# A graph-attention kernel on 8 cores: weight pieces per head, counted on one semaphore, and new orders in the first half

### What does this kernel compute?

```python
h = relu(layernorm(x));  deg = adj.sum(1)
x = x + deg[:, None] * (h @ Wi.T + b) + adj @ (h @ Wj.T)        # first layer, 256 nodes x 256 features
h = relu(layernorm(x))
Wh = einsum('bnf,hfo->bhno', h, W_heads)                         # 4 heads, second layer
f1, f2 = Wh . a[:, :O], Wh . a[:, O:]
e = leaky(f1[:, :, None] + f2[:, None, :]);  attn = softmax(where(adj > 0, e, -1e9))
h = elu(attn @ Wh), heads side by side                           # 256 x 1024
out = elu(the same attention once more, one head, W_out, a_out)
y = relu(out @ w1 + b1) @ w2 + b2 + out
x = x + layernorm(y) * gamma + beta
```

### Which lines change?

The weights of the heads and of the second layer are rounded and subtracted in four pieces of 128x512, one per head, and the low parts are counted on one semaphore each, where there was one semaphore per piece. The order lists of all four computing engines are rewritten, mostly for batches 0 and 1, with other PSUM banks. Some pieces change the engine: the rounding of the adjacency matrix goes from VectorE to ScalarE, the conversion of its second half from ScalarE to VectorE, and several `normalise`, `ht_high` and `affine_2` steps change places.

```diff
-        WO_CHUNKS, WV_CHUNKS = 2, 2
+        WO_CHUNKS, WV_CHUNKS = H, H
-        wv_lo, wo_lo = [sem(f"wv_lo_done{j}") for j in range(WV_CHUNKS)], [sem(f"wo_lo_done{j}") for j in range(WO_CHUNKS)]
+        wv_lo, wo_lo = sem("wv_lo_done"), sem("wo_lo_done")
...
 TensorE, features(c, b):
-                for j in sorted({h * WV_CHUNKS // H for h in heads_of_chunk(c)}):
-                    pe.wait_ge(wv_lo[j], 1)
+                pe.wait_ge(wv_lo, heads_of_chunk(c)[-1] + 1)
...
 TensorE, order:
             gathered(0)
-            pe.wait_ge(degrees, 2)
             turn_h1(0)
+            spread_bias()
             spread_a(0)
-            spread_bias()
             own_products(0)
             neighbour_products(0)
+            gathered(1)
+            turn_h1(1)
+            pe.wait_ge(x1_ready, 1)
             spread_a(1)
-            pe.wait_ge(deg_b_ready, 2)
-            gathered(1)
-            pe.wait_ge(x1_ready, 1)
-            turn_h1(1)
+            pe.wait_ge(degrees, 2)
             spread_a(2)
             own_products(1)
+            pe.wait_ge(columns1_ready, 1)
+            spread_a(3)
             neighbour_products(1)
+            pe.wait_ge(columns1_ready, 2)
+            gathered(2)
+            pe.wait_ge(columns1_ready, 3)
             turn_h2(0)
-            spread_a(3)
-            gathered(2)
-            pe.wait_ge(columns1_ready, 1)
+            pe.wait_ge(columns1_ready, 4)
+            turn_h1(2)
+            pe.wait_ge(deg_b_ready, 2)
+            features(1, 0)
             features(2, 0)
-            pe.wait_ge(columns1_ready, 2)
-            turn_h1(2)
-            pe.wait_ge(x1_ready, 2)
-            features(1, 0)
             features(0, 0)
...
 ScalarE, order:
             own_scaled(1)
             wv_high(0)
+            h1t_high(1)
+            aht_high(1)
+            wv_high(1)
+            wij_high(1)
             affine_1(2, 0)
-            h1t_high(1)
             affine_1(2, 1)
-            aht_high(1)
+            wv_high(2)
             h1_high(2)
-            wv_high(1)
+            own_scaled(2)
             affine_2(0, 1)
             affine_2(0, 0)
-            own_scaled(2)
+            wv_high(3)
             h2t_high(0)
...
 GpSimd, order:
             rstd_1(3)
+            wv_low(0)
             rstd_2(0)
-            wv_low(0)
-            h1_low(2)
             wv_low(1)
             wij_low(1)
+            h1_low(2)
+            wv_low(2)
+            rstd_1(4)
+            wv_low(3)
```

More of the change, by code:

```diff
@@ L123, in gnn_block_kernel @@
         BANK_BIAS = 3
[L124 to L137, removed]
+        BANK_SPREAD = [4, 5, 0, 4]
+        BANK_H1T = [2, 7, 4, 7]
+        BANK_AH = [1, 6, 5, 6]
+        BANK_X1 = [5, 1, 4, 5]
+        BANK_H2T = [0, 5, 6, 3]
+        BANK_L2 = [0, 4, 6, 4]
+        BANK_OT = [0, 5, 3, 0, 0]
+        BANK_FF = [3, 0, 6, 3, 7]
+        BANK_Y = [4, 6, 1, 0, 2]
+        BANK_WH = [[0, 2, 6, 0], [2, 0, 0, 2], [6, 4, 6, 0]]
+        BANK_ROWS = [[6, 4, 2, 2], [7, 7, 5, 6], [5, 1, 0, 2]]
+        BANK_PT = [[7, 4, 2, 1, 0], [6, 3, 2, 4, 0], [5, 3, 6, 2, 0], [6, 3, 7, 3, 0], [3, 7, 3, 7, 3]]
+        BANK_PV = [[7, 4, 7, 5, 0], [4, 2, 3, 4, 0], [5, 2, 2, 0, 0], [6, 5, 6, 1, 0], [2, 5, 7, 4, 5]]
+        HEAD_ORDER = [[3, 1, 2, 0], [3, 1, 2, 0], [1, 2, 3, 0], [0, 3, 2, 1]]
         def tiles(k):
@@ L435, in _ @@
             wo_low(0)
-            normalise(3, 0)
             wo_low(1)
+            wo_low(2)
+            normalise(0, 0)
+            wo_low(3)
             rstd_2(2)
+            w1_low()
+            x1_plus_beta(0)
             rstd_2(3)
             normalise(1, 1)
+            normalise(2, 1)
             normalise(3, 1)
-            normalise(2, 1)
+            pt_low(2, 1)
             x1_plus_beta(1)
-            w1_low()
-            pt_low(2, 1)
+            normalise(0, 2)
+            w2_low()
             x1_plus_beta(2)
-            w2_low()
-            normalise(0, 2)
             ht_low(2, 1)
-            normalise(2, 2)
             out_plus_b2(0)
@@ L454, in _ @@
             ht_low(0, 2)
+            normalise(1, 3)
+            normalise(2, 3)
+            normalise(0, 3)
             out_plus_b2(1)
-            normalise(0, 3)
-            hidden_low(1)
             pt_low(4, 2)
@@ L798, in _ @@
             turn_p(2, 1)
+            pe.wait_ge(pt_lo[0], 2)
+            head_out(0, 1)
             pe.wait_ge(z_ready[1], 3)
-            head_out(0, 1)
             rows_of(2, 0)
+            pe.wait_ge(pt_hi[2], 2)
+            turn_p(3, 1)
             pe.wait_ge(hh_ready[1], 2)
-            turn_p(3, 1)
             head_out(2, 1)
@@ L1141, in _ @@
             wv_high(0)
+            h1t_high(1)
+            aht_high(1)
+            wv_high(1)
+            wij_high(1)
             affine_1(2, 0)
-            h1t_high(1)
             affine_1(2, 1)
-            aht_high(1)
+            wv_high(2)
             h1_high(2)
-            wv_high(1)
+            own_scaled(2)
             affine_2(0, 1)
             affine_2(0, 0)
-            own_scaled(2)
+            wv_high(3)
             h2t_high(0)
-            wij_high(1)
+            aht_high(2)
+            h1t_high(2)
+            w1_high()
             wo_high(0)
             wo_high(1)
-            aht_high(2)
-            h1t_high(2)
+            wo_high(2)
+            affine_1(3, 0)
+            wo_high(3)
             features_high(2, 0)
-            features_high(1, 0)
[L1159 to L1166, removed]
+            affine_2(1, 0)
+            affine_1(3, 1)
+            affine_2(1, 1)
+            features_high(0, 0)
+            h1_high_x(3)
+            own_scaled(3)
+            features_high(1, 0)
+            leaky(0, 0)
+            h2t_high(1)
+            leaky(2, 0)
+            h1t_high(3)
+            leaky(3, 0)
             leaky(1, 0)
-            h2t_high(1)
-            leaky(0, 0)
-            leaky(3, 0)
             aht_high(3)
-            h1t_high(3)
-            leaky(2, 0)
             probs(1, 0)
@@ L1179, in _ @@
             normalise(2, 0)
-            w2_high()
+            normalise(3, 0)
             pt_high(2, 0)
-            normalise(0, 0)
             elu_exp(1, 0)
             pt_high(3, 0)
+            leaky(3, 1)
             pt_high(0, 0)
-            leaky(2, 1)
             elu_exp(2, 0)
             features_high(1, 1)
-            affine_2(2, 0)
-            leaky(3, 1)
-            leaky(1, 1)
[L1192 to L1195, removed]
-            probs(2, 1)
[L1197 to L1205, removed]
+            ht_high(1, 0)
+            elu_exp(3, 0)
+            affine_2(2, 1)
+            leaky(0, 1)
+            features_high(0, 1)
+            elu_exp(0, 0)
+            leaky(2, 1)
+            h2t_high(2)
+            features_high(2, 1)
+            leaky(1, 1)
+            probs(1, 1)
+            probs(3, 1)
+            probs(0, 1)
+            ht_high(0, 0)
+            pt_high(1, 1)
+            probs(2, 1)
+            affine_2(3, 1)
             pt_high(0, 1)
+            w2_high()
             leaky(1, 2)
@@ L1209, in _ @@
             pt_high_kept(2, 1)
-            features2_high(0)
             elu_exp(0, 1)
             pt_high(3, 1)
+            leaky(0, 2)
             features_high(0, 2)
+            ht_high(1, 1)
+            elu_exp(3, 1)
+            elu_exp(2, 1)
             probs(1, 2)
-            elu_exp(2, 1)
-            elu_exp(3, 1)
+            features_high(1, 2)
             leaky(4, 0)
+            probs(4, 0)
+            h2t_high(3)
             probs(0, 2)
[L1219 to L1224, removed]
             pt_high(1, 2)
@@ L1485, in masked @@
                 if u == 0:
-                    for j in range(WV_CHUNKS):
-                        dve.wait_ge(wv_lo[j], 1)
+                    dve.wait_ge(wv_lo, WV_CHUNKS)
                 dve.wait_ge(rows_psum[k], b + 1)
@@ L1546, in elu_max @@
                 if b == 0:
-                    for j in range(WO_CHUNKS):
-                        dve.wait_ge(wo_lo[j], 1)
+                    dve.wait_ge(wo_lo, WO_CHUNKS)
                     dve.wait_ge(columns2_ready, COLUMNS2)
@@ L1708, in _ @@
             h1t_low(3)
+            aht_low(3)
+            keep_f12(1)
+            inverse(1, 0)
+            first_residual(2)
             features_low(0, 0)
-            aht_low(3)
-            inverse(1, 0)
-            keep_f12(1)
-            first_residual(2)
+            inverse(2, 0)
             first_residual(3)
-            inverse(2, 0)
             masked(0, 1)
+            pt_low(1, 0)
             inverse(3, 0)
-            pt_low(1, 0)
             inverse(0, 0)
@@ L1723, in _ @@
             pt_low(3, 0)
+            elu_max(1, 0)
             pt_low(0, 0)
+            elu_max(2, 0)
+            features_low(1, 1)
+            layer2_columns_high()
             shift_2(2)
-            elu_max(1, 0)
-            affine_2(2, 1)
-            layer2_columns_high()
-            ht_high(1, 0)
```

(56 more changed lines are left out.)

106 lines of the change are left out of this document (50 added, 56 removed).

### Where does the old version spend its time?

The page is one execution under the profiler, slowest core; times in us unless marked ns, Lnnn a source line. Parts: engine busy times, 40 slices in busy tenths (PEclk is TensorE's granted clock), DMA queues, the critical chain, the costliest instruction groups (busy, mean ns, idle before and its releaser), DMA issues.

```text
span 143.7 us, 3293 instructions; the slowest of 8 cores (142.8 to 143.7 us)
## 1 busy us (share of the span) xinstructions
PE 136.5 (95%) x1016; PEld 128.7 (90%) x1016; DVE 120.7 (84%) x405; ACT 112.1 (78%) x268; POOL 55.8 (39%) x56
## 2 busy tenths in 40 slices
PE   6999799999999999999999999999999999999970
PEld 2478589999999999999999999999999999978950
DVE  2448899999989998998998499899976979666983
ACT  4574799699998999999999995999969883068210
POOL 2333999708269303497602224300361070320121
PEclk9999999999999999999999999999999999999996
DMA  5889984000000000000000000000200000000122
GB/s 98 189 231 276 286 245 108 2 0 0 5 0 2 0 5 0 2 0 0 5 2 2 0 5 0 0 2 5 68 7 0 5 0 0 0 5 28 45 73 73
DMA packets 6722, 6.37 MB, mean 44 GB/s; under 512 B 817, under 2 KB 6578, under 8 KB 6706
## 3 DMA queue, kind: packets, MB, share of 16 engines
q1 hardware_dynamic: 6706, 6.17, 16.0%
HBM read 5.12 MB, written 1.05 MB: 43 GB/s over the span
## 4 chain that ended last, share of the span: by engine, by line
PE 83%; DMA 6%; SPq 4%; issue 1%; ACT 1%; DVE 1%; POOLq 1%; POOL 0%; ACTq 0%
PE bank L477 47%; PE bank L658 16%; PE bank L495 9%; DMA z_all<-in_L_gnn_W_heads_dram 6%; PE bank L486 6%; PE bank L603 3%; SPq L247 1%; PE bank L687 1%; SPq L261 1%; PE bank L613 1%; PE bank L702 1%; SPq L255 1%; POOLq L34 1%; ACT h_f L966 0%; ACT wv_hi L944 0%
## 5 line engine op out<-in xcount | busy, mean ns | idle before, releaser
L1034 ACT ACTIVATE p_all<-z_all,negm 128x256 f32<-128x256 f32 x40 | 19.9, 504 | 0.2 <-DVE negm L1502 0.2
L1023 ACT ACTIVATE z_all<-z_all,f 128x256 f32<-128x256 f32 x40 | 17.8, 507 | 0.4 <-DVE m L1492 0.4
L1492 DVE CUSTOM_DVE_ANT_0 z_all<-bank,mask 128x256 f32<-128x256 f32 x40 | 14.5, 419 | 3.0 <-PE bank L603 1.7
L397 POOL TENSOR_TENSOR p_all<-p_all,rinv 128x512 f32<-128x512 f32 x8 | 8.7, 1097 | 18.4 <-DVE rinv L1524 18.3
L1327 DVE TENSOR_TENSOR pt_lo<-bank,pt_hi 128x512 fp32r<-128x512 f32 x17 | 11.6, 686 | 2.4 <-ACT pt_hi L1050 2.4
L477 PE MATMUL bank<-pt_hi,wh_hi 128*128 128x256 f32 x64 | 13.6, 292 | 0.0
L658 PE MATMUL bank<-wo_hi,ht_hi 128*128 128x258 f32 x64 | 13.2, 288 | 0.0
L658 PE MATMUL bank<-wo_lo,ht_hi 128*128 128x258 f32 x64 | 12.9, 283 | 0.0
L1050 ACT ACTIVATE pt_hi<-bank 128x512 fp32r<-128x512 f32 x17 | 9.9, 595 | 3.8 <-PE bank L495 3.8
L477 PE MATMUL bank<-pt_hi,wh_lo 128*128 128x256 f32 x64 | 12.7, 279 | 0.0
L1552 DVE SCALAR_TENSOR_TENSOR hh_all<-p_all,bank 128x512 f32<-128x512 f32 x16 | 10.8, 680 | 1.5 <-ACT p_all L1071 1.3
(11 more groups left out here) (186 smaller groups left out, 412.4 us busy)
## 6 DMA issues: line engine op xcount, KB each, us to landing
z_all<-in_L_gnn_W_heads_dram SPq DMA_DIRECT2D x4, 256.0 KB, 8.5
hh_all<-in_L_gnn_W_out_dram SPq DMA_DIRECT2D x1, 1024.0 KB, 9.5
x_all<-in_x_dram SPq DMA_DIRECT2D x3, 256.0 KB, 6.9
out_dram<-x_all SPq DMA_DIRECT2D x3, 256.0 KB, 2.8
wij<-in_L_gnn_W_t_dram SPq DMA_DIRECT2D x2, 256.0 KB, 4.8
w_f<-in_L_gnn_w_dram SPq DMA_DIRECT2D x2, 256.0 KB, 6.3
x_all<-in_x_dram SPq DMA_DIRECT2D x2, 128.0 KB, 2.2
p_all<-in_adj_t_dram SPq DMA_DIRECT2D x2, 128.0 KB, 3.6
```

The lines of the kernel that those rows point to most:

```text
L397: nc.gpsimd.tensor_tensor(p[h], p[h], rinv[h][:, b].broadcast_to([P, NT, N]), ALU.mult).then_inc(pn_ready[h], 1)
L1023: nc.scalar.activation(z[h][:, i, :], z[h][:, i, :], ACT.Prelu, bias=f1, alpha=SLOPE).then_inc(leaky_ready[h], 1)
L1034: last = nc.scalar.activation(p[h][:, i, :], z[h][:, i, :], ACT.Exp, bias=m, accum_out=rsum[h][:, b, i, :])
L1492: last = nc.vector.tensor_tensor_reduce(z[h][:, i, :], tiles(BANK_ROWS[k][b])[:, h % 2, :], mask[:, i, :], 1.0, -3e38, ALU.add, ALU.max, m ...
```

### How long did it take before?

| what | us |
|---|---|
| median of 3 runs | 145.91 |
| the profiled execution's own time | 145.88 |
| its span, slowest core (core 4) | 143.7 |
| spans of the 8 cores | 142.8 to 143.7 |
| TensorE busy (share of the span) | 136.5 (95%) |
| VectorE busy | 120.7 (84%) |
| ScalarE busy | 112.1 (78%) |
| GpSimd busy | 55.8 (39%) |

### What did the forecast say?

TensorE was taken to bound the kernel; of 1.1 us won at its late gap, 0.4 to 0.6 us would remain at 24 us, so 0.5 us off 145.91 gave 145.4 us, 8 times in 10 within 144.5 to 146.3 us.

### Did it help?

New time over old: 1.0124, so slower.

The kernel after takes 147.61 us (median of 6 runs, 146.72 to 148.52) against 145.78 us for the kernel before (6 runs, 145.57 to 146.0): a ratio of 1.0124, with a 95% interval of 1.0097 to 1.0152. It is 1.8 us slower, and its runs lie 1.8 us apart where those of before lie 0.4 us apart. In what follows a run that lies over 1.5% above the fastest of its kernel is named and left out of the median. The profiled execution took 147.18 us, its slowest core (core 3) has a span of 145.4 us for 143.7 us, and the spans of the cores run from 144.1 to 145.4 us.

What follows compares the result with a forecast made beforehand.

Steps and rivals of the forecast that it cites:

- TensorE bounds the kernel: Whole kernel: TensorE works almost without a pause from 18.17 us to about 137 us.
- its one late gap: TensorE's 1.18 us pause ahead of the first layer's products of batch 1, waiting for ScalarE's copy; 1.1 us won there.
- The copy should start near 16.5 us and the products near 17.05: ScalarE's copy and TensorE's first-layer products of batch 1, after halving the head-weight rounding to about 0.55 us: 1.1 us won.
- The head products of batch 0 can start only near 24.05 us: ScalarE normalises batch 0 later for the second layer; 24.00 us before, though one 0.44 us turn is already done.
- The subtraction for batch 2 ends near 22.3 us: This 1.28 us step moves behind two weight pieces and ends about 0.2 us after TensorE wants it.
- Later, TensorE had practically no waits to lose: After 24 us the new orders can only keep TensorE without waits or add some tenths.
- The tail after 137 us is the same: End of the kernel, after TensorE's nearly unbroken work: no change expected.
- The strongest way to the other side: 24 to 100 us: late roundings or low parts, 1.2 us new pauses, 146.6 us; slower by over 0.2%: chance 0.21.

### Why was the prediction wrong?

The prediction was 145.4 us, 0.5 us faster, within 144.5 to 146.3 us; the kernel took 147.61 us, 1.8 us slower.

**The main cause** is that the new orders bring VectorE 0.95 us later (median of the cores) to its first masked scores, 33.12 us for 32.17, and that from 16 to 36 us VectorE has next to no slack: the kernel before with 1.2 us more work on VectorE alone took 146.73 us for 145.80, with the later points of TensorE 1.06 us later. Of the 0.95 us, 0.85 lie between VectorE's first sum of head columns and its masked scores (16.71 us for 15.86): about 0.5 are its wait for ScalarE's copy, which stands behind the rounding that waits for the last transfer (16.24 us with that line moved back), 0.2 its wait for the turned h2, 0.1 operations on 128x2 values. A further part is the last store, held up by a fetch of instructions: that fetch, brought into the kernel before, cost 0.3 us.

**"TensorE bounds the kernel", so its one late gap is what can be won: this is the step that failed.** TensorE has practically no listed pause from 18 to 137 us in the kernel before. But it is held by VectorE all the same: its products of batch 1 start 0.05 us behind the end of VectorE's low part of the head products (36.30 us for 36.24 on core 4, and so on all cores). And the windows view of the kernel before, core 6, shows VectorE busy 19.86 of the 20 us from 16 to 36 us (busy time of TensorE, its weight loads, VectorE, ScalarE, GpSimd; granted clock, DMA share, GB/s):

```profile
16.00:36.00 20.00, 19.41 (x139) 18.48 (x138) 19.86 (x96) 18.24 (x35) 14.47 (x11) 1.00 0.38 91
```

VectorE was in the prediction only as a risk, one of two engines called 90 to 95% busy; in the table of the kernel before it is busy 3.93 of 4 us from 20 to 24 and again from 24 to 28 us, 98%. TensorE's gap ahead of the products of batch 1 was time in which the other engines worked on. When batch 0 was normalised and turned earlier and TensorE reached the first head products 1.3 us earlier (23.44 us for 24.71, 0.6 us of it an earlier start of that execution), its later products were not earlier at all (36.80 us for 36.59), and the time was 147.60 us for 147.12. VectorE set the pace there too, and it had become slower: 17.03 us for 16.24 to the masked scores, because its 128x2 operations, held by GpSimd's subtractions, took 1.84 us for 0.82. What TensorE's gain is worth with VectorE as it was, no run shows.

How the waits for the turned h2 and the 128x2 operations come about is read from one core, 6, in both traces, on which ScalarE did not wait for the last transfer. From the first sum of head columns to the low part of the turned h2 it needs 7.41 us before (16.09 to 23.50) and 8.04 us after (16.50 to 24.54). Of the 0.63 us, 0.32 are in `shift_2(0)`, whose 128x2 operation now meets a GpSimd subtraction. Before, then after with GpSimd's row:

```profile
18.83 0.15 DVE L1387 SCALAR_TENSOR_TENSOR nb<-mv,rs 128x2 f32<-128x2 f32 x1
```

```profile
20.73 0.47 DVE L1389 SCALAR_TENSOR_TENSOR nb<-mv,rs 128x2 f32<-128x2 f32 x1
21.12 0.41 DVE L1345 CUSTOM_DVE_ANT_0 p_all<-z_all,bank 128x256 f32<-128x256 f32 x1
```

```profile
19.91 1.27 POOL L316 TENSOR_TENSOR wij_lo<-wij,wij_hi 128x512 fp32r<-128x512 f32 x1
```

From start to next start it took 0.39 us for 0.07. (On four other cores of the kernel before the same operation was held too, for 0.28 to 0.40 us.) Another 0.23 us is VectorE's wait for ScalarE's copy of h2, which is later because TensorE turns h2 later; 0.12 us is another small shift that moved in front, 0.07 us a cast, and 0.11 us are saved elsewhere. By the masked scores 0.18 us of this are won back, in part because a later 128x2 operation, held in the kernel before (0.30 us), is not held here, so that core 6 needs 0.45 us more in all. Which of these makes up the loss of time was not tried by itself.

**"The copy should start near 16.5 us and the products near 17.05": right in mechanism, too large in size.** The copy started at 16.76 us on the slowest core, the products at 17.50, for 18.17 on the core shown before. In the median of the cores it was 17.55 us for 17.71: the core that was read had the longest gap, 1.18 us, where others had 0.4 to 0.7 us. One core's gap was taken for all.

**"The head products of batch 0 can start only near 24.05 us": 0.46 us short.** They started at 24.51 us in the median. Left out of the sum was what lies between the turn of h2 and the products: 0.60 us of copy, and only a turn of 0.44 us to fill it. The trace has 0.42 us of pause there. By the prediction's own numbers 0.39 us of the gain were left at this point (24.00 us and 0.44 us of turning, against 24.05), not 0.4 to 0.6; measured, TensorE was 0.5 us behind instead (24.51 us against 23.55 and 0.44).

**"The subtraction for batch 2 ends near 22.3 us": right** (21.06 plus 1.30 us), and it cost TensorE no pause in the list.

**"Later, TensorE had practically no waits to lose": wrong in its use.** An engine without waits in the list can still get new ones. The new ones, 0.5 and 0.3 us on the slowest core, come from `w1_high`, put in front of ScalarE's other work while it waits for the last transfer. The diff shows the move; the prediction did not price it. ScalarE stood still for 1.0 to 1.9 us on five of eight cores; on those five TensorE needed 5.15 to 5.43 us from `rows_of(0, 0)` to the products of batch 1, on the other three 4.70 to 4.71 us. With that line alone moved back the kernel took 147.12 us, 0.5 us less, though the two intervals overlap; with it alone moved up, the kernel before took 149.74 us, 3.9 us more.

**"The tail after 137 us is the same": wrong.** Its instructions are the same, its last store is not. The kernel after's VectorE program has 581 instructions for 577, and the last 8 KB fetch of instructions falls into the store. In the kernel before with four instructions more on VectorE the fetch moved there as well, and it took 146.10 us for 145.77. The Trainium skill says, in "Runtime: NRT & Kernel Launch", section "Instruction fetch mechanics", that a sequencer fetches its next page through a DMA queue of its own while it executes the current one, and that the cost of crossing a boundary is "mostly hidden". The trace agrees that these are packets on queues of their own, of 8 and 16 KB; the one that fell into the last store was not hidden.

**The strongest way to the other side was named and under-sized.** The prediction gave 146.6 us for roundings or low parts later than TensorE wants them; that is what happened, at ScalarE and VectorE, but with the store it came to 147.61 us. How the 1.8 us divide is known only in part. The store's fetch cost 0.3 us in the kernel before. VectorE's lag of 0.95 us should cost about 0.8 us, an estimate from the run with more work on VectorE, where a lag of 1.06 us cost 0.93; in it lies what moving the rounding back gave, 0.5 us at most. The rest, about 0.7 us, stays open: 0.08 us lie between the masked scores and the last group of products, and the profiled execution, at 147.18 us, was itself 0.4 us faster than the median. The orders of VectorE and GpSimd, and the banks, were not put back as a whole. The four pieces themselves cost nothing that can be measured: alone in the kernel before they gave 145.93 us (0.9991 to 1.0032).

### What carries over to other kernels?

When an engine shows no pause, look in the same window for a second engine that is as full: two engines at 97 to 99% can share the pace, and a gap closed in one is worth nothing while the other comes no earlier. A list of waits can hide such a hold-up: compare the start of the products with the end of what their code waits for. And look at the side effects of a move: a step taken from one engine's way here put another engine's small operations into the way of GpSimd. Price every instruction that waits for the last transfer by what stands behind it in its own list; it is late by the arrival on the slowest core. Read a pause on several cores before it is put into a sum.

### What did the runs show of the hardware?

- A small VectorE operation (128x2) can be held until GpSimd's running operation on 128x512 ends: 1.07 us for 0.17, 0.47 for 0.15. The held operation's end lies within 0.03 us of GpSimd's (27.28 and 27.25 us; 21.20 and 21.18 us). In one kernel in which GpSimd's subtraction ran elsewhere the operation took 0.17 us on all eight cores; in the next, in which the subtraction ran at the same time, 1.05 to 1.07 us on all eight. The Trainium skill says in "SBUF — State Buffer", section "SBUF: two separate sides", that VectorE and GpSimd share a pair of ports as an exclusive lock for the whole instruction, taken by VectorE operations in a 2-port mode or, against a GpSimd operation that reads SBUF, with two SBUF inputs; the ends in these rows agree with that.
- Four instructions more or less on one engine move the last fetch of 8 KB from 2.5 us behind the last store to 1.0 to 1.6 us ahead of its end. In the kernel after, the last of 16 transfer engines then signals 0.14 to 0.74 us behind the one before it. It need not: in a variant of the kernel after with the start, the normalising of batch 0 and the late rounding in other places, the fetch starts 1.0 to 1.4 us ahead of the store's end too, but on six cores the last signal comes within 0.1 us of the one before it, and VectorE's last operation started 0.35 us late instead; why was not tried.
- The scatter between runs goes with the late wait and the fetch in the store: 146.72 to 148.52 us (6 runs) with both, 146.80 to 147.55 us (8 runs) with the fetch alone, 147.11 to 147.19 us (4 runs) with neither, in otherwise similar orders.
